# A two-layer graph network on one core: the node map's writes, the second layer's update and one copy change their places

## The chip, the cores and the metric

The kernel runs on one core of a Trainium2 chip. The metric is the device time of one execution in microseconds; three runs of the kernel before gave 1245.46, 1247.26 and 1251.21, median 1247.26.

## What is computed

50,000 nodes with 128 features each, 12,500 edges (sorted by their target) with 128 features each, all float32. Both layers normalize the nodes and add their result to them:

```
h = relu(layernorm(x))
# layer 0
u = segment_sum(h[src], dst) + segment_sum(edge_attr, dst)
out = relu(u @ W1 + b1) @ W2 + b2 + h
x = x + layernorm(out) * gamma + beta
h = relu(layernorm(x))
# layer 1; edge_index = (src, dst)
messages = silu(concat([h[src], edge_attr]) @ mw1 + mb1)
agg = segment_sum(messages, dst)
x = x + h + silu(concat([h, agg]) @ uw1 + ub1) @ uw2 + ub2
```

A node that is no edge's target has u = 0 and agg = 0. The kernel computes every node as if it were such a node (dense work) and then overwrites the targets' rows.

## The kernel before

**Tiles and ticks.** A tile has 896 rows (7 groups of 128). There are 56 dense tiles (all nodes), 14 source tiles (for each edge its source node's row) and 14 destination tiles (its target's row). `plan` gives the order, one tile q for each tick: ticks 0 to 22 hold the 14 source tiles with 9 dense ones among them, 23 to 26 are dense, 27 to 54 take destination and dense tiles by turns, 55 to 83 are dense. Every engine's program is written out tick by tick, and a tile passes through it in stages: in tick s VectorE takes the statistics of tile s, ScalarE normalizes it (L927, the first pass), VectorE adds layer 0's constant row and takes statistics of tile s-2, ScalarE's second pass (L948) normalizes that one, VectorE finishes x1 of tile s-4 and ScalarE's third pass (L1000) makes its h1. VectorE computes all scales of a tick in a chain of small instructions (L1205 at the start of its tick, L1221 at the end of the chain); ScalarE's tick waits for the chain of the next one.

**Dense tiles** go on: PE transposes h1 (L1118), VectorE copies that from PSUM (L1311, h1T), PE multiplies it by uw1 (L1148, called u here), ScalarE applies silu (L983), PE forms the result (L405, L1101, L1105) and VectorE adds x1 (L1304); SyncE stores it (L767).

**Source tiles**: SyncE loads the edge features, PE transposes them (L1085), ScalarE copies them (L958), PE adds the transposed h (L1074), VectorE scans over them in order of the targets (L299), which gives the segment sums. **Destination tiles** load these sums (uT) and go through W1 and W2 in four chunks: PE product (L1054), ScalarE relu (L939, hidden), PE product (L1065). Their h1 goes to HBM twice, as rows and transposed (L1317 copies it, L761 stores it).

**POOL (GpSimd)** issues every gather and scatter, seven indirect transfers for a tile: the rows of x for source and destination tiles, three ticks ahead (L844, which waits until the buffer's last tile has passed ScalarE); the map from node to edge row, written in the source ticks (L861) and read in the destination ticks (L877, L904); the message's replacement rows (L897); the final scatter of the targets' rows (L527).

**Messages** of edge tile i run from tick MSG0 + i = 59 + i on (SyncE loads, POOL gathers one tick later, PE and ScalarE two and three later, store in the fourth, scan in the fifth). **The update** of edge tile i runs from tick UPD0 + i = 79 + i on: SyncE loads the summed messages (L435), h1 transposed (L438) and x1 (L441), PE's product follows in the next tick (L480, L481), ScalarE's silu (L468), PE's output in the second (L493, L497), VectorE's addition in the third (L458), the store in the fourth, POOL's load in the fifth (L513) and its scatter in the sixth, once the dense stores of these rows are done.

Buffers are reused: the lists MT, MMASK, MSUM and UA, UHT, UYS name old tiles for new uses. A branch on a flag holds a slow way for unsorted edges; it isn't taken here.

Of the kernel before, what the change touches and what calls it, by code (L numbers as in the profile page):

```python
# [37 lines left out]
G = 7  # L38
GR = G * P
# [12 lines left out]
def plan(n_edge_groups, n_dense_groups):  # L52
# [10 lines left out]
    msg = len(first + gap + second) + 4  # L63
    return kinds, [], len(first), msg, msg + n_edge_groups + 6
# [18 lines left out]
def gnn_program(nc, x, e, src_t, dst_t, prev_t, keys, after, ident, edge_no, edge_row, w1, b1, w2, b2, gamma, beta,  # L83
# [13 lines left out]
    MEET1 = MSG0 + NG + 6  # L97
    TICKS = max(UPD0 + NG + 7, NQ + 9)
    LAST_DST = max(q for q in range(NQ) if kinds[q] == DST)
# [64 lines left out]
    with ctx:  # L164
# [252 lines left out]
        UA = [UT[0][:], UT[1][:], SUM[0][:], SUM[1][:]]  # L417
        UHT = [HTD[0][:], HTD[1][:], VT[0][:], VT[1][:]]
# [155 lines left out]
        def sums_sync(sp, layer):  # L574
            source = (vt_d, mt_d)[layer]
            with sp.If(flagged(sp)):
# [8 lines left out]
                sp.wait_ge(targets[layer], NG * 32)  # L585

# [19 lines left out]
        def sums_vector(dve, layer):  # L606
            with dve.If(flagged(dve)):
# [14 lines left out]
                dve.wait_ge(sums_done[layer], NG)  # L622

# [76 lines left out]
        def _(sp):  # L700
# [9 lines left out]
            def step(t):  # L710
# [58 lines left out]
                if there:  # L769
                    if n == 0:  # L770
# [38 lines left out]
            def meet1():  # L809
                for n in range(4):  # L810
                    sp.wait_ge(msg_stored[n], 16 * ((NG - n + 3) // 4))
                    sp.wait_ge(msum_stored[n], 16 * ((NG - n + 3) // 4))
                sums_sync(sp, 1)

            run(sp, step, -3, TICKS, loops, {0: lambda: leaders_sync(sp), MEET: meet, MEET1: meet1})

        @block.gpsimd
        def _(pool):
# [11 lines left out]
            def step(t):  # L830
# [537 lines left out]
```

## Time and profile before

| | us |
|---|---|
| median of 3 runs | 1247.26 |
| the profiled execution | 1251.65 |
| its span | 1249.4 |
| busy: PE, VectorE, ScalarE, POOL | 804.4, 989.4, 851.3, 745.7 |
| mean granted TensorE clock | 0.821 |

The page's slices show the course:

```profile
DVE  3676987878999889999999999999999998752100
ACT  0356686657789878999999878888877777552100
POOL 5788887887347756777777104777771000555674
PEclk9855666556669999999999857799998878999955
```

Each digit is the busy share of a fortieth of the span (31.2 us) in tenths; the last line is the clock granted to TensorE, in tenths of full speed. The first third holds the source tiles, the next the destination tiles, then come messages beside dense tiles; POOL stands still twice; at the end POOL's scatters run alone. Where a line holds several waits, the profile names what came last.

### The profile page before, as it was taken

How to read it: one execution, taken by the hardware profiler on the slowest of the kernel's cores; microseconds unless marked ns; L12 is line 12 of the kernel's file. 1: busy time of each engine (PE TensorE's matmuls, PEld its weight loads, DVE VectorE, ACT ScalarE, POOL GpSimd, SP SyncE). 2: the span in 40 equal slices, each digit the busy share in tenths (PEclk: the TensorE clock that was granted, in tenths of full speed). 3: DMA queues.
4: the chain of work that ended last, by engine and by line, in shares of the span. 5: the costliest groups of instructions: out<-in, count | busy, mean ns of one | idle time of the engine just before them, and what ended most of it. 6: DMA issues, size and time to landing. Idle time of an engine off the chain costs nothing. (4 is left out here: it accounts for less than half of the span.)

```text
span 1249.4 us, 14237 instructions
## 1 busy us (share of the span) xinstructions
PE 804.4 (64%) x3728; PEld 514.5 (41%) x3728; DVE 989.4 (79%) x2425; ACT 851.3 (68%) x1948; POOL 745.7 (60%) x808
## 2 busy tenths in 40 slices
PE   1211333333448998898998755888868778899900
PEld 1111222222225675565565523454544445556600
DVE  3676987878999889999999999999999998752100
ACT  0356686657789878999999878888877777552100
POOL 5788887887347756777777104777771000555674
PEclk9855666556669999999999857799998878999955
DMA  5467454535342323443433426476774365776631
GB/s 154 105 163 210 142 151 140 188 126 191 118 152 89 100 105 108 146 161 110 168 136 104 162 103 205 158 240 250 248 274 159 135 208 189 229 232 220 241 99 43
DMA packets 77614, 201.84 MB, mean 162 GB/s; under 512 B 20429, under 2 KB 23366, under 8 KB 77532
## 3 DMA queue, kind: packets, MB, share of 16 engines
q1 hardware_dynamic: 57596, 174.99, 41.6%
q0 software_dynamic: 19936, 25.93, 7.6%
q8 instruction: 30, 0.49, 0.2%
q14 instruction: 52, 0.43, 0.1%
HBM read 110.54 MB, written 96.64 MB: 166 GB/s over the span
## 5 line engine op out<-in xcount | busy, mean ns | idle before, releaser
L927 ACT ACTIVATE work<-x_in,minus_mean_rstd,rstd 128x128 f32<-128x128 f32 x588 | 234.9, 482 | 122.0 <-DVE minus_mean_rstd L1221 122.0
L844 POOL DMA_INDIRECT x_in<-in_x,gather_index x196 | 225.3, 1149 | 61.8 <-issue 61.8
L1148 PE MATMUL ps<-h1T,UW 128*128 128x512 f32 x224 | 133.6, 733 | 161.6 <-DVE h1T L1311 161.6
L1000 ACT ACTIVATE h<-x,minus_mean_rstd,rstd 128x128 f32<-128x128 f32 x588 | 234.7, 484 | 0.0
L948 ACT ACTIVATE work<-work,minus_mean_rstd,rstd 128x128 f32<-128x128 f32 x588 | 234.3, 482 | 0.0
L287 DVE BATCH_NORM_STATS2 stats<-x_in 128x6 f32<-128x256 f32 x336 | 141.1, 423 | 40.3 <-DMA x_in<-in_x,gather_index 40.3
L897 POOL DMA_INDIRECT msg_h<-h_dst_scratch,gather_index x98 | 125.3, 1278 | 29.3 <-issue 29.3
L1148 PEld LDWEIGHTS ps<-h1T,UW 128*128 128x128 f32 x224 | 48.9, 240 | 220.3 <-DVE h1T L1311 180.8
L983 ACT ACTIVATE silu<-ps,UB 128x896 f32<-128x896 f32 x56 | 56.2, 1003 | 121.0 <-PE ps L1148 103.2
L877 POOL DMA_INDIRECT map_value<-slot_of_node_scratch,map_index x98 | 114.7, 1170 | 33.0 <-issue 33.0
L861 POOL DMA_INDIRECT slot_of_node_scratch<-map_value,map_index x98 | 116.9, 1193 | 27.8 <-issue 27.8
L287 DVE BATCH_NORM_STATS2 stats<-work 128x6 f32<-128x256 f32 x336 | 125.9, 415 | 0.0
L287 DVE BATCH_NORM_STATS2 stats<-x 128x6 f32<-128x256 f32 x336 | 119.2, 417 | 2.9
L1074 PE MATMUL ps<-ident,work 128*128 128x128 f32 x98 | 24.6, 429 | 138.2 <-ACT hidden L958 138.2
L1054 PE MATMUL ps<-uT,W 128*128 128x512 f32 x224 | 100.0, 570 | 18.5 <-ACT hidden L939 18.5
L1105 PEld LDWEIGHTS ps<-UW,silu 128*128 128x128 f32 x784 | 100.7, 199 | 16.2 <-issue 2.4
L1101 PE MATMUL ps<-h,ident 128*128 128x512 f32 x224 | 105.5, 596 | 0.0
L1304 DVE TENSOR_TENSOR y<-ps,x 128x896 f32<-128x896 f32 x56 | 60.6, 1082 | 56.4 <-PE ps L1105 52.0
L1105 PE MATMUL ps<-UW,silu 128*128 128x128 f32 x784 | 100.3, 282 | 0.0
L1065 PE MATMUL ps<-W,hidden 128*128 128x128 f32 x784 | 93.5, 277 | 0.0
L1065 PEld LDWEIGHTS ps<-W,hidden 128*128 128x128 f32 x784 | 89.7, 192 | 5.2 <-issue 5.2
L1258 DVE TENSOR_TENSOR x_beta<-x_in,beta_row 128x896 f32<-128x896 f32 x84 | 90.9, 1082 | 0.0
(131 smaller groups left out, 1465.3 us busy)
## 6 DMA issues: line engine op xcount, KB each, us to landing
x_in<-in_x SPq DMA_DIRECT2D x56, 448.0 KB, 4.6
out<-y SPq DMA_DIRECT2D x56, 448.0 KB
same_key_row<-same_key_scratch SPq DMA_DIRECT2D x22, 448.0 KB, 6.4
sumT_scratch<-sumT SPq DMA_DIRECT2D x22, 448.0 KB, 6.1
uT<-sumT_scratch SPq DMA_DIRECT2D x22, 448.0 KB, 4.6
e_in<-in_e SPq DMA_DIRECT2D x14, 448.0 KB, 5.4
eT_scratch<-hidden SPq DMA_DIRECT2D x14, 448.0 KB, 3.7
vT_scratch<-vT SPq DMA_DIRECT2D x14, 448.0 KB, 4.0
```

Of the source, the lines that this page charges most:

```text
L287: return dve.bn_stats(st[:, which, 2 * j:2 * j + 2, :].rearrange("p t k -> p (t k)"), paired(rows, j))
L844: pool.indirect_dma_start(out=X[(s + 3) % 4][:, u, :], out_offset=None, in_=x, in_offset=bass.IndirectOffsetOnAxis(ap=IX[n % 2][:, u:u + 1 ...
L861: pool.indirect_dma_start(out=slot_d, out_offset=bass.IndirectOffsetOnAxis(ap=MX[n % 2][:, u:u + 1], axis=0), in_=MV[n % 2][:, u:u + 1], i ...
L877: pool.indirect_dma_start(out=MV[n % 2][:, u:u + 1], out_offset=None, in_=slot_d, in_offset=bass.IndirectOffsetOnAxis(ap=MX[n % 2][:, u:u ...
L897: pool.indirect_dma_start(out=MH[n % 4][:, u, :], out_offset=None, in_=hd_d, in_offset=bass.IndirectOffsetOnAxis(ap=IX[n % 2][:, u:u + 1], ...
L927: ins = act.activation(W[s % 4][:, u, :], X[s % 4][:, u, :], ACT.Relu, bias=nb[:, 0, u:u + 1], scale=rs[:, 0, u:u + 1])
L948: ins = act.activation(W[(s - 2) % 4][:, u, :], W[(s - 2) % 4][:, u, :], ACT.Identity, bias=nb[:, 1, u:u + 1], scale=rs[:, 1, u:u + 1])
L1000: ins = act.activation(H1[q % 2][:, u, :], Z[q % 4][:, u, :], ACT.Relu, bias=nb[:, 2, u:u + 1], scale=rs[:, 2, u:u + 1])
L1065: ins = pe.matmul(PS[3][:, u * P:(u + 1) * P], HD[:, c, u * P:(u + 1) * P], W2[:, c, :], start=False, stop=(c == HC - 1), skip_group_check ...
L1101: pe.matmul(PS[2][:, lo:hi], ID[:], flat(H1[(s - 6) % 2])[:, lo:hi], start=False, stop=False, skip_group_check=True)
L1105: ins = pe.matmul(PS[2][:, u * P:(u + 1) * P], S1[n % 2][:, u, :], U2[:], start=False, stop=True, skip_group_check=True)
L1148: ins = pe.matmul(PS[0][:, lo:hi], UW[:, 0, :], flat(HT[number(s - 5) % 2])[:, lo:hi], start=True, stop=True)
```

## The change

1. The map of source tile n is no longer written by POOL in the tick of that tile, but in the n-th dense tick (SLOTS): ticks 2, 5, 7, 10, 12, 15, 17, 20, 22, 23, 24, 25, and the last two both in tick 26.
2. Messages start at tick 57 instead of 59, the update at tick 73 instead of 79. The program has 94 ticks instead of 100. The update's tiles lie in other buffers (those of the messages' masks and products), and SyncE's loads are split: h1 transposed in the update's first tick, summed messages and x1 two ticks later, each with waits for what leaves the buffer.
3. ScalarE copies the transposed h1 of a dense tile instead of VectorE, between its first and second pass; in ticks where hidden chunks run (`full`), behind the second pass.

```diff
-    msg = len(first + gap + second) + 4
-    return kinds, [], len(first), msg, msg + n_edge_groups + 6
+    msg = len(first + gap + second) + 2
+    return kinds, [], len(first), msg, msg + n_edge_groups + 2
...
+    SLOTS = {}
+    for q in range(NQ):
+        if kinds[q] == DENSE and len(SLOTS) < NG - 1:
+            SLOTS[q] = [len(SLOTS)]
+    SLOTS[max(SLOTS)].append(NG - 1)
...
-        UA = [UT[0][:], UT[1][:], SUM[0][:], SUM[1][:]]
-        UHT = [HTD[0][:], HTD[1][:], VT[0][:], VT[1][:]]
+        UA = [MMASK[(NG + k) % 4] for k in range(4)]
+        UHT = [MT[(NG + k) % 4] for k in range(4)]
...
         def update_sync(sp, t):
             i, n, there = update(t)
-            if not there:
-                return
-            if n == 0:
-                sp.wait_ge(msum_done, NG)
-            if n >= 4:
-                sp.wait_ge(um_done, i - 3)
-            sp.dma_start(UA[n % 4], sum_d[1, i]).then_inc(ua_in[n % 4], 16)
-            if n >= 4:
-                sp.wait_ge(uy_mm, i - 3)
-            sp.dma_start(UHT[n % 4], ht_d[i]).then_inc(uh_in[n % 4], 16)
-            if n >= 4:
-                sp.wait_ge(uy_done, i - 3)
-            sp.dma_start(UZ[n % 4][:], group_rows(zd_d, i * GR)).then_inc(uz_in[n % 4], 16)
+            if there:
...
+                if n >= 4:
+                    sp.wait_ge(uy_mm, i - 3)
+                else:
+                    k = NG - 4 + n
+                    sp.wait_ge(msum_done, k + 1)
+                    sp.wait_ge(msg_stored[k % 4], 16 * (k // 4 + 1))
+                sp.dma_start(UHT[n % 4], ht_d[i]).then_inc(uh_in[n % 4], 16)
+            i, n, there = update(t, 2)
+            if there:
+                if n >= 4:
+                    sp.wait_ge(um_done, i - 3)
+                else:
+                    sp.wait_ge(msum_done, NG - 3 + n)
+                sp.wait_ge(msum_stored[n % 4], ring4(n))
+                sp.dma_start(UA[n % 4], sum_d[1, i]).then_inc(ua_in[n % 4], 16)
+                if n >= 4:
+                    sp.wait_ge(uy_done, i - 3)
+                else:
+                    sp.wait_ge(mt_done, NG)
+                sp.dma_start(UZ[n % 4][:], group_rows(zd_d, i * GR)).then_inc(uz_in[n % 4], 16)
...
-                if is_kind(s, SRC):
-
-                    n = number(s)
-                    if s == 0:
+                for n in SLOTS.get(s, ()):
+                    if n == 0:
...
+                def transposed():
+                    n = number(s - 5)
+                    act.wait_ge(t_done, n + 1)
+                    if n >= 2:
+                        act.wait_ge(u_done, n - 1)
+                    act.copy(flat(HT[n % 2]), PS[0][:, 0:GR]).then_inc(ht_done, 1)
+
+                full = is_kind(s, DST) or is_kind(s + 1, DST)
                 if is_kind(s + 1, DST):
                     hidden(2, -1)
+                if is_kind(s - 5, DENSE) and not full:
+                    transposed()
...
+                if is_kind(s - 5, DENSE) and full:
+                    transposed()
...
-                if is_kind(s - 6, DENSE):
-                    n = number(s - 6)
-                    dve.wait_ge(t_done, t.at(lambda q: number(q) + 1, 6))
-                    if n >= 2:
-                        dve.wait_ge(u_done, t.at(lambda q: number(q) - 1, 6))
-                    dve.tensor_copy(flat(HT[n % 2]), PS[0][:, 0:GR]).then_inc(ht_done, 1)
```

The rest of the diff suits the branch that isn't taken to the new buffers and moves it by a few ticks.

**POOL from source to destination tiles.** Before, from the last map write on (line numbers of the kernel before; `slot_of_node_scratch` is the map):

```order
L861 DMA slot_of_node_scratch<-map_value,map_index 50000x1 x7
L837 COPY gather_index<-dst_gather_index 128x7
L410 TENSOR_TENSOR sink<-ones 1x1
L844 DMA x_in<-in_x,gather_index 128x128 x7
L837 COPY gather_index<-dst_gather_index 128x7
L410 TENSOR_TENSOR sink<-ones 1x1
L844 DMA x_in<-in_x,gather_index 128x128 x7
L871 COPY map_index<-src_index 128x7
```

Now, from the tenth map write on (line numbers of the changed kernel: L871 is the gather, L886 the map write):

```order
L886 DMA slot_of_node_scratch<-map_value,map_index 50000x1 x7
L864 COPY gather_index<-dst_gather_index 128x7
L416 TENSOR_TENSOR sink<-ones 1x1
L871 DMA x_in<-in_x,gather_index 128x128 x7
L881 COPY map_index<-leader_index 128x7
L882 COPY map_value<-edge_row_in_scratch 128x7
L416 TENSOR_TENSOR sink<-ones 1x1
L886 DMA slot_of_node_scratch<-map_value,map_index 50000x1 x7
L881 COPY map_index<-leader_index 128x7
L882 COPY map_value<-edge_row_in_scratch 128x7
L416 TENSOR_TENSOR sink<-ones 1x1
L886 DMA slot_of_node_scratch<-map_value,map_index 50000x1 x7
```

Four map writes now stand behind the first gather for a destination tile, two of them ahead of the second such gather.

**ScalarE in two ticks of the destination stage**, before, the first with four activations between its passes and the next:

```order
L927 ACTIVATE work<-x_in,minus_mean_rstd,rstd 128x128 x7
L948 ACTIVATE work<-work,minus_mean_rstd,rstd 128x128 x7
L939 ACTIVATE hidden<-ps,B 128x896
L983 ACTIVATE silu<-ps,UB 128x896
L939 ACTIVATE hidden<-ps,B 128x896
L1000 ACTIVATE h_1<-x_1,minus_mean_rstd,rstd 128x128 x7
```

and now (L952, L983 and L1037 are the three passes, L972 the copy, L964 hidden, L1020 silu):

```order
L952 ACTIVATE work<-x_in,minus_mean_rstd,rstd 128x128 x7
L983 ACTIVATE work<-work,minus_mean_rstd,rstd 128x128 x7
L972 COPY h1T<-ps 128x896
L964 ACTIVATE hidden<-ps,B 128x896
L1020 ACTIVATE silu<-ps,UB 128x896
L964 ACTIVATE hidden<-ps,B 128x896
L1037 ACTIVATE h_1<-x_1,minus_mean_rstd,rstd 128x128 x7
```

The copy has come in between the second pass and the first hidden chunk.

**SyncE at the start of the update**, before (L717 loads x, L435, L438 and L441 load for the update):

```order
L717 DMA x_in<-in_x 128x896
L767 DMA out<-y 128x896
L435 DMA uT<-sumT_scratch 128x896
L438 DMA h1T_dst<-h1T_dst_scratch 128x896
L441 DMA msg_h<-x_dst_scratch 128x896
```

and now in the first tick with all three (L743 loads x, L822 stores a message sum, L446 loads h1 transposed for one update, L454 and L459 load sums and x1 for the one two before):

```order
L743 DMA x_in<-in_x 128x896
L793 DMA out<-y 128x896
L822 DMA sumT_scratch<-sumT 128x896
L446 DMA vT<-h1T_dst_scratch 128x896
L454 DMA uT<-sumT_scratch 128x896
L459 DMA msg_h<-x_dst_scratch 128x896
```

The load of the sums has moved from the tick ahead of PE's product to the tick behind the one in which that product stands.

## Rows read from the trace of the kernel before

**Rows 1.** Busy us of each engine in stretches between tick starts.

```profile
core 0: us, PE busy (x) PEld busy (x) DVE busy (x) ACT busy (x) POOL busy (x), PEclk, DMA share, GB/s
113.45:326.54 213.09, 80.92 (x312) 54.75 (x312) 169.14 (x411) 143.42 (x341) 170.23 (x178) 0.60 0.50 160
...
446.53:702.07 255.54, 229.81 (x1235) 152.00 (x1233) 235.88 (x607) 228.40 (x515) 182.96 (x197) 0.99 0.39 136
702.07:790.72 88.65, 51.55 (x183) 29.85 (x183) 86.34 (x223) 70.46 (x176) 21.59 (x23) 0.65 0.44 155
790.72:962.23 171.51, 138.57 (x590) 83.24 (x590) 169.55 (x377) 140.94 (x314) 113.15 (x104) 0.93 0.68 233
```

**Rows 2.** Groups by line: busy, mean ns of one | idle before.

```profile
L844 POOL DMA_INDIRECT x_in<-in_x,gather_index x196 | 225.3, 1149 | 61.8 <-issue 61.8
L861 POOL DMA_INDIRECT slot_of_node_scratch<-map_value,map_index x98 | 116.9, 1193 | 27.8 <-issue 27.8
L1311 DVE COPY h1T<-ps 128x896 f32<-128x896 f32 x56 | 60.5, 1079 | 18.8 <-PE ps L1118 18.8
L973 ACT COPY hidden<-ps 128x896 f32<-128x896 f32 x14 | 12.5, 891 | 0.0
```

**Rows 3.** Timeline, ticks 10 and 11: start, us, engine, line [idle before].

```profile
156.61 2.80 ACT L927 ACTIVATE work<-x_in,minus_mean_rstd,rstd 128x128 f32<-128x128 f32 x7 [4.91 <-DVE minus_mean_rstd L1221]
...
162.94 1.76 PE L1074 MATMUL ps<-ident,work 128*128 128x128 f32 x7 [10.64 <-ACT hidden L958]
...
164.79 2.08 DVE L299 TENSOR_TENSOR_SCAN sumT<-same_key_row,sumT,ps 128x896 f32<-128x896 f32 x1 [2.17 <-issue]
...
170.50 2.80 ACT L927 ACTIVATE work<-x_in,minus_mean_rstd,rstd 128x128 f32<-128x128 f32 x7 [4.11 <-DVE minus_mean_rstd L1221]
...
174.81 0.17 DVE L1205 TENSOR_SCALAR chain<-stats 128x21 f32<-128x21 f32 x1
```

**Rows 4.** Timeline of POOL ahead of the destination tiles.

```profile
351.56 0.18 POOL L410 TENSOR_TENSOR sink<-ones 1x1 f32<-1x1 f32 x1 [24.96 <-ACT work L927]
...
370.91 0.18 POOL L410 TENSOR_TENSOR sink<-ones 1x1 f32<-1x1 f32 x1 [7.84 <-ACT work L927]
...
402.13 1.00 POOL L844 DMA_INDIRECT x_in<-in_x,gather_index  x1 [0.30 <-issue]
```

**Rows 5.** Timeline of one period of two ticks in the destination stage.

```profile
629.28 2.80 ACT L927 ACTIVATE work<-x_in,minus_mean_rstd,rstd 128x128 f32<-128x128 f32 x7 [1.02 <-DVE minus_mean_rstd L1221]
...
633.73 1.77 PE L1148 MATMUL ps<-h1T,UW 128*128 128x512 f32 x4 [0.72 <-DVE h1T L1311]
...
634.68 0.98 ACT L939 ACTIVATE hidden<-ps,B 128x896 f32<-128x896 f32 x1
...
637.53 1.01 ACT L939 ACTIVATE hidden<-ps,B 128x896 f32<-128x896 f32 x1 [0.97 <-PE ps L1054]
...
638.59 1.77 PE L1054 MATMUL ps<-uT,W 128*128 128x512 f32 x4 [1.10 <-ACT hidden L939]
...
644.13 1.09 DVE L1304 TENSOR_TENSOR y<-ps,x 128x896 f32<-128x896 f32 x1 [1.19 <-PE ps L1105]
...
652.11 1.26 ACT L927 ACTIVATE work<-x_in,minus_mean_rstd,rstd 128x128 f32<-128x128 f32 x3 [1.02 <-DVE minus_mean_rstd L1221]
```

**Rows 6.** Timeline of a message tick, PE.

```profile
882.43 2.50 PE L1148 MATMUL ps<-h1T,UW 128*128 128x512 f32 x4 [3.37 <-DVE h1T L1311]
```

**Rows 7.** Timeline of update ticks and of the last scatter group.

```profile
1104.53 1.08 DVE L458 TENSOR_TENSOR e_in<-ps,msg_h 128x896 f32<-128x896 f32 x1
...
1112.50 0.58 POOL L513 DMA_DIRECT2D e_in<-y_dst_scratch  x1 [3.24 <-DMA y_dst_scratch<-e_in]
...
1116.95 1.09 DVE L1311 COPY h1T<-ps 128x896 f32<-128x896 f32 x1 [2.63 <-PE ps L1118]
1117.96 1.08 DVE L458 TENSOR_TENSOR e_in<-ps,msg_h 128x896 f32<-128x896 f32 x1
...
1228.60 0.24 POOL L519 COPY gather_index<-leader_index 128x7 int32<-128x7 int32 x1
```

**Rows 8.** Timeline of SyncE's queue in an early update tick.

```profile
1020.97 0.33 SPq L717 DMA_DIRECT2D x_in<-in_x  x1
```

**Rows 9.** DMA issues by line: KB each, median us to landing.

```profile
sumT<-sumT_scratch SPq DMA_DIRECT2D x6, 448.0 KB, 5.3
```

More of the change, by code:

```diff
@@ L96, in gnn_program @@
     MEET = src_span + 1
-    MEET1 = MSG0 + NG + 6
+    MEET1 = MSG0 + NG + 3
     TICKS = max(UPD0 + NG + 7, NQ + 9)
+    SLOTS = {}
[3 more added lines that the diff above has]
+    SLOTS[max(SLOTS)].append(NG - 1)
+    assert max(SLOTS) < min(q for q in range(NQ) if kinds[q] == DST)
     LAST_DST = max(q for q in range(NQ) if kinds[q] == DST)
@@ L428, in update_sync @@
             i, n, there = update(t)
-            if not there:
-                return
-            if n == 0:
-                sp.wait_ge(msum_done, NG)
-            if n >= 4:
-                sp.wait_ge(um_done, i - 3)
-            sp.dma_start(UA[n % 4], sum_d[1, i]).then_inc(ua_in[n % 4], 16)
-            if n >= 4:
-                sp.wait_ge(uy_mm, i - 3)
-            sp.dma_start(UHT[n % 4], ht_d[i]).then_inc(uh_in[n % 4], 16)
-            if n >= 4:
-                sp.wait_ge(uy_done, i - 3)
-            sp.dma_start(UZ[n % 4][:], group_rows(zd_d, i * GR)).then_inc(uz_in[n % 4], 16)
+            if there:
+                if n == 0:
+                    for k in range(2):
+                        sp.wait_ge(htd_stored[k], 16 * (NG // 2))
+                        sp.wait_ge(zd_stored[k], 16 * (NG // 2))
+                if n >= 4:
[18 more added lines that the diff above has]
+                sp.dma_start(UZ[n % 4][:], group_rows(zd_d, i * GR)).then_inc(uz_in[n % 4], 16)
         def update_store(sp, t):
@@ L585, in sums_sync @@
                 sp.wait_ge(targets[layer], NG * 32)
+                if layer == 1:
+                    sp.dma_start(MSUM[(NG - 2) % 4], sum_d[1, NG - 2]).then_inc(targets[layer], 16)
+                    sp.dma_start(MT[(NG - 1) % 4], sum_d[1, NG - 1]).then_inc(targets[layer], 16)
+                    sp.wait_ge(targets[layer], NG * 32 + 32)
         def sums_pe(pe, layer):
@@ L622, in sums_vector @@
                 dve.wait_ge(sums_done[layer], NG)
+                if layer == 1:
+                    dve.wait_ge(targets[layer], NG * 32 + 32)
+                    dve.memset(MMASK[(NG - 1) % 4], 0.0).then_inc(sums_done[layer], 1)
+                    dve.wait_ge(sums_done[layer], NG + 1)
         def setup_vector(dve):
@@ L811, in meet1 @@
                     sp.wait_ge(msg_stored[n], 16 * ((NG - n + 3) // 4))
-                    sp.wait_ge(msum_stored[n], 16 * ((NG - n + 3) // 4))
+                sp.wait_ge(msum_done, NG - 1)
+                for n in (NG - 5, NG - 4, NG - 3):
+                    sp.wait_ge(msum_stored[n % 4], ring4(n))
                 sums_sync(sp, 1)
-            run(sp, step, -3, TICKS, loops, {0: lambda: leaders_sync(sp), MEET: meet, MEET1: meet1})
+            run(sp, step, -3, TICKS, loops, {0: lambda: leaders_sync(sp), MEET: meet, MEET1 + 1: meet1})
         @block.gpsimd
```

10 lines of the change are left out of this document (5 added, 5 removed).

## Prediction

> **What bounds the kernel now.** The page comes first: no engine is full over the span (VectorE 79%), and the chain of waits is no help, as it holds one line of POOL's scatters. So I cut the span by stages, at the first instruction of VectorE's ticks: its per-tile code L1205 runs once a tick, and the starts of ticks 8, 23, 33, 55, 63 and 76 are 113.45, 326.54, 446.53, 702.07, 790.72 and 962.23 [rows 1]. (A stage without a row of its own lies between its neighbours' ends.) The reader is to see five regimes.
>
> Ticks 8 to 23, source tiles: 14.2 us a tick, VectorE busy 169 of 213, POOL 170 in calls and, with the pauses between calls, without a break. A gather of seven calls costs 7 x (1.149 + 0.315) = 10.2, a map seven times 1.193 + 0.284 = 10.3 [rows 2], each with its copies about 11. There are three of each in five ticks. Ticks 33 to 55, a destination and a dense tile by turns: PE, VectorE and ScalarE each about 90% busy, POOL 72%. Ticks 55 to 76: VectorE 170 of 172 us in the message stage, PE waiting for its copy. Then dense and update together, 13.43 a tick. Last, POOL's scatters alone, to 1249.4.
>
> **The profiled execution** took 1251.65 for its span of 1249.4, so 2.25 lie around it; the median of the runs is 1247.26, 0.9965 of it. I sum the span and convert at the end. A difference under 0.5% is no change here.
>
> **Part 1, the map in dense ticks.** No call goes or comes: 14 maps stay, of which 9 lie in dense ticks among the source tiles and 5 behind them. With three gathers and two maps POOL needs 55 to 57 us for five ticks, where it took 71. But another loop is next: the scan of a source tile waits for PE's transposes, these for ScalarE's copy behind two passes. From a tile's first pass (156.61) to its scan (164.79) it is 8.2, from that scan to the next first pass 5.7 (170.50), so two source tiles in a row cost 13.9 [rows 3]. Across a dense tick: 9.0 to the end of the tick (10.0 less the copy that leaves VectorE, 164.79 to 174.81), some 7 until ScalarE is free to begin the pass, 8.2 again, together 24.4 (estimate from these rows). Five ticks hold one of the first and two of the second: 62.7. Three such periods are 188 for the 213 of before. Ahead of them about 5 come from the fourth source gather, which no longer has a map before it (bounds 0 and 10.3). Tick 23 starts at 296, 30 earlier.
>
> **What POOL still owes then.** Five maps are left, and POOL keeps its order: the first destination gather waits for ScalarE's first pass of tile 23, and maps 10 to 13 stand behind it. Before, POOL had put out the gather for tick 31 at 403.1, after idling 25.0, 7.8 (and 0.9) for ScalarE [rows 4]. The work ahead of that gather is the same, 403.1 - 33.7 = 369.4; its new idle time I estimate as 23 among the source ticks, where gathers wait for the pass of the tile four before, 20 ahead of the first destination gather, and 3 until the maps have landed. The gather is out at 415 and landed at 418. VectorE would be at tick 31 near 388: it stalls some 30 us. Tick 31's rest (9) and tick 32 (12) put tick 33 at 439, where before it was 446.5. So of 30 us only 7 or 8 remain. Bounds: no idle time at all (tick 33 at 410, VectorE's own pace) and the old order's time (446).
>
> The Trainium skill (GPSIMD Engine Reference, Key points) says that GpSimd shares its SBUF interfaces with VectorE and contends with its instructions of two SBUF inputs; by that, a denser VectorE would stretch POOL's groups. If it did so by a tenth over the 14 maps and 17 gathers up to tick 33, that would add some 30 us there. The trace speaks against it: with VectorE 79% busy a group takes 11, and from tick 33 to 55, where it is 92% busy, POOL's two groups of a pair take 183 / 11 = 16.6 in calls and about 4.3 of pauses, 21 in all [rows 1]. I take nothing for it.
>
> **Part 2, ScalarE copies.** The copy costs VectorE 1.08 (start to start 1.0) and ScalarE 0.89 [rows 2]. What it brings hangs on the stage.
>
> *Destination and dense tiles (ticks 33 to 55).* The period of two ticks is one closed chain, each link without slack [rows 5]: ScalarE's first pass 629.28; second pass; hidden chunk 0 at 634.68; PE's chunk 1 behind it; ScalarE's chunk 1 at 637.53 after waiting 0.97 for PE; PE's chunk 2 at 638.59 after waiting 1.10; dense product; VectorE's addition at 644.13 after waiting 1.19; its other copy, the chain of the next tick, and the first pass again at 652.11. That is 22.83. VectorE's copy is not in it, as it ends before the wait of 1.19. In the new order the copy stands behind the second pass and ahead of chunk 0, and PE's product u, L1148 (633.73, 1.8 long), waits for it, with chunk 1 behind. So: passes 5.4, copy 0.94, u 1.77, chunk 1 1.81, and ScalarE's chunk 1 starts 9.9 after the first pass where it was 8.25. The period grows by 1.67 to 24.5. Eleven periods: 269.5, and tick 55 starts at 708.5, 6 later than before. Bounds: 0 (if PE's u had slack that the rows don't show), and 2.7 a pair if the whole copy and u's full wait come in. I take 1.67, as every link has its row.
>
> *Ticks 55 to 63.* Eight ticks of 11.1. Four lose VectorE's copy, but ScalarE with the copy, a silu waiting for a slow u, and three passes needs about 10.7 in a dense tick. Messages now start two ticks earlier and two of their scans (2.1 each) fall in here, with a hold of about 3 while POOL's first message gathers arrive. -4 +4.2... nearly even: 88, tick 63 at 796.5.
>
> *Message stage.* VectorE was the bound (13.19 a tick), PE waited 3.4 for its copy [rows 6]. Less 1.0 makes 12.2. ScalarE then has 8.1 of passes, two copies, two silus, near 12.0, and the loop PE transposes, copy, second pass, message copy, message product, dense product comes to 12.3. I take 12.5 as they don't mesh for nothing, 3 more once: 13 ticks are 165.5 and tick 76 starts at 962, as before (bounds 12.2 and 13.2 a tick, 159 to 175).
>
> **Part 3, the update six ticks earlier.** Before, ticks 78 to 82 hold neither messages nor updates, and update i is added in tick 82 + i; now in tick 76 + i. This is the real gain. All 14 updates then run beside dense tiles. Such a tick was 13.43 (1104.53 to 1117.96), a PE round with a wait of 2.63 of VectorE for PE inside [rows 7]. ScalarE copying instead saves about 0.2: 13.2. For the first six the new place of the loads decides: SyncE now issues the aggregate's load of update n one tick after its h1 load, behind that tick's x load, which waits for ScalarE's first pass (before, x load 1020.97, update loads right behind [rows 8]). First pass 6.0 into the tick, x load 2.8 later, three to four issues 1.8, landing 5.3 [rows 9]: 15.9. Then PE's update product 3.6, dense product 3.8, update output 3.2, addition 1.1: 27.6 for two ticks, 13.8 each. From 76: 6 x 13.85 + 8 x 13.2 = 189, last addition at 1151. Bounds 13.2 and 14.8 a tick (185 and 207).
>
> Behind it: POOL's load 8.0 after the addition's start, so 6.9 after its end (1104.53 to 1112.50), the scatter of group 12 about 10.5, then the last group and the end of the program, 1249.4 - 1228.6 = 20.8 [rows 7]: 38.2. POOL isn't the bound, since it needs 10.5 a group and gets one each 13.2. The last dense tile's sum follows the last update's by some 7 us, so its store lands before the last group's scatter. A start-up hitch adds 3 (before, tick 82 had one of 4).
>
> **Sum.** 962 + 189 + 38.2 + 3 = 1192; with 2.25 it is 1194, times 0.9965 1190 us, 4.6% faster. Per part: map -7.5, copy +13.5 in the destination stage and -6 in the message stage, early update -57.
>
> **Rivals.** *A. No lengthening among destination tiles.* If PE can slip u into its waits, the period stays 22.8 and POOL's stall is shorter: -18 and up to -12, 1162. For it: PE waits 2.0 of each 22.8. Against: the waits are all before the very links in question.
> *B. ScalarE takes VectorE's place.* It has 8.1 of passes a tick and now every copy. If the message tick stays at 13.2, and update ticks reach 14.2 because ScalarE and PE wait for each other, +10 and +12: 1212. For it: silu waits for PE in most ticks. Against: ScalarE is busy 141 of 172 there [rows 1], so it has room for 12 copies of 0.9.
> *C. PE's clock falls (slower than before).* The pair's closed chain holds about 9 us of PE work. The granted clock was 0.99 there with PE busy 230 of 256, 0.93 at 139 of 172, and 0.65 at 52 of 89 [rows 1]. A period of 24.5 spreads PE thinner, 230 / 11 of 24.5, 85% busy. At the lower level, 1.2 GHz, those 9 us double: 33 a pair, +95 over eleven, 1285, slower. It decides from about 5 us a pair, a granted clock near 0.75. For it: each stage with emptier PE has the lower clock. Against: the message stage at 81% still had 0.93.
> *D. The update doesn't get ahead*, its loads held by SyncE's queue for all 14 or by buffers that the messages free (each load now waits for the last scans): half of part 3 goes, about 1220, or nearly all of it if ticks 74 to 76 jam.
>
> **Chances.** Forecast 0.50 (1172 to 1208), A 0.18, B 0.17 with the milder D, C 0.08, no measurable change (harsh D) 0.07 with half of it just faster. Eight in ten: 1152 to 1228. Faster by over 0.5% 0.87, within 0.05, slower 0.08.
>
> **What would show it.** Right: tick 23 near 296, no gap in the scan loop shorter than 13.9, VectorE waiting once for an indirect gather at tick 31 (20 to 35 us), pairs of 24.5 with the y addition waiting 3 to 4 for PE, message ticks 12.2 to 12.7, first scatter near 1000, the last addition near 1151. Wrong: pairs of 22.8 or over 26, no stall at 31, a granted clock under 0.9 from tick 33 to 55, or POOL's scatters back to back from the start.

## The result and the profile after

The changed kernel took 1215.77 us (median of four runs, 1211.17 to 1219.65), the one before 1246.44 beside it: ratio 0.9745, 95% interval 0.9702 to 0.9788. So it is 2.5% faster, where the forecast was 4.6% (1190). The profiled execution took 1211.17 for a span of 1208.6, the shortest of the four. Its stages can be set against the forecast's span of 1192. Gains in medians and in profiled spans are not the same: for the kernels below they differ by up to 12 us (experiment 2).

These are the stages of the changed kernel, cut as in [rows 1] at the starts of ticks 8, 23, 33, 55, 63, 76, 82 and 88 (the line of VectorE's chain that marks a tick is now L1242):

```profile
core 0: us, PE busy (x) PEld busy (x) DVE busy (x) ACT busy (x) POOL busy (x), PEclk, DMA share, GB/s
107.61:297.71 190.10, 83.44 (x312) 56.10 (x312) 164.08 (x406) 148.15 (x347) 142.70 (x149) 0.61 0.58 179
297.71:435.67 137.96, 86.55 (x412) 55.29 (x413) 100.98 (x268) 107.07 (x243) 90.81 (x101) 0.81 0.29 87
435.67:710.02 274.35, 231.16 (x1244) 154.91 (x1242) 225.69 (x595) 237.22 (x524) 188.07 (x206) 0.98 0.37 127
710.02:804.22 94.20, 53.73 (x205) 31.93 (x205) 83.94 (x218) 76.00 (x181) 32.27 (x33) 0.71 0.50 178
804.22:968.40 164.18, 137.14 (x588) 81.95 (x588) 158.40 (x366) 152.79 (x333) 105.64 (x93) 0.96 0.71 241
968.40:1068.14 99.74, 77.97 (x368) 48.01 (x368) 68.04 (x169) 61.93 (x138) 23.35 (x30) 0.92 0.61 214
1068.14:1147.64 79.50, 73.44 (x372) 47.34 (x372) 57.53 (x141) 56.52 (x124) 62.14 (x68) 1.00 0.73 242
```

Set against the forecast, stage by stage:

| stage | forecast | measured | difference |
|---|---|---|---|
| start of tick 23 | 296 | 297.7 | +1.7 |
| ticks 23 to 33 | 143 | 138.0 | -5.0 |
| ticks 33 to 55 | 269.5 | 274.4 | +4.9 |
| ticks 55 to 63 | 88 | 94.2 | +6.2 |
| ticks 63 to 76 | 165.5 | 164.2 | -1.3 |
| ticks 76 to 82 | 83.1 | 99.7 | **+16.6** |
| tick 82 to the last addition (1173.19) | 105.6 | 105.1 | -0.5 |
| last addition to the end, with the hitch of 3 | 41.2 | 35.4 | -5.8 |

The differences add up to 16.8, the gap between 1192 and 1208.6 up to rounding. The seven smaller ones cancel (12.8 one way, 12.6 the other), which is luck. What is left is one stage of six ticks. The windows show what kind of time it is: in ticks 76 to 82 no engine is above 78% busy, and DMA is at 61%, below the 73% of the ticks behind it, which hold the same work for PE (x368 and x372) and take 13.2 each. So each tick waits for something that the tick before it sets off: a ring of waits, which experiments 1 and 7 test.

**One slow tick.** In the timelines of the changed kernel the columns are start, duration, engine, line. SyncE's queue first:

```profile
998.65 0.33 SPq L743 DMA_DIRECT2D x_in<-in_x  x1
999.03 0.43 SPq L793 DMA_DIRECT2D out<-y  x1
999.50 0.43 SPq L446 DMA_DIRECT2D h1T_dst<-h1T_dst_scratch  x1
1000.03 1.00 SPq L454 DMA_DIRECT2D same_key_row<-sumT_scratch  x1
```

then ScalarE and PE in the same tick:

```profile
994.93 1.01 ACT L486 ACTIVATE hidden<-ps,UB 128x896 f32<-128x896 f32 x1 [1.50 <-PE ps L499]
...
995.84 2.79 ACT L952 ACTIVATE work<-x_in,minus_mean_rstd,rstd 128x128 f32<-128x128 f32 x7
...
1006.77 1.10 PE L498 MATMUL ps<-vT,UW 128*128 128x512 f32 x2 [1.65 <-issue]
...
1010.05 1.01 ACT L486 ACTIVATE hidden<-ps,UB 128x896 f32<-128x896 f32 x1 [0.47 <-PE ps L499]
...
1010.96 2.40 ACT L952 ACTIVATE work<-x_in,minus_mean_rstd,rstd 128x128 f32<-128x128 f32 x6
```

The ring reads: ScalarE's first pass (995.84, 2.8) lets SyncE issue the x load (998.65), the aggregate's load goes out behind it (1000.03), it lands and PE's update product starts 6.7 later (1006.77). It takes 3.2, ScalarE's update silu follows (1010.05), and the next first pass is queued behind that silu (1010.96). 2.8 + 1.4 + 6.7 + 3.2 + 1.0 is 15.1, the length of this tick. The profile gives only "issue" as releaser of L498; in the kernel this product waits for its loads and for the silu before it, and experiment 1 shows that it is the load. The last x load is issued at 1047.02; from tick 82 there is none left for SyncE to wait with, and the ticks fall to 13.2.

The longer of the slow ticks have the same ring with longer parts. In tick 80:

```profile
1031.06 0.94 SPq L454 DMA_DIRECT2D uT<-sumT_scratch  x1
...
1038.32 1.93 PE L498 MATMUL ps<-h1T_dst,UW 128*128 128x512 f32 x2 [2.17 <-issue]
```

The load came 7.3 after its issue, and the product took 5.0 (silu at 1043.30), as its first matmuls ran near the lower of TensorE's two levels (granted clock 0.54 from 1038.32 to 1042.00): 2.8 + 1.4 + 7.3 + 5.0 + 0.9 is 17.4, the 17.34 of this tick up to rounding.

**Where the copy shows.** The groups of the page for it and the two that wait, busy, mean ns | idle before:

```profile
L1185 PE MATMUL ps<-h1T,UW 128*128 128x512 f32 x224 | 122.7, 679 | 122.6 <-ACT h1T L972 122.4
...
L1341 DVE TENSOR_TENSOR y<-ps,x 128x896 f32<-128x896 f32 x56 | 60.6, 1082 | 114.6 <-PE ps L1142 101.0
...
L972 ACT COPY h1T<-ps 128x896 f32<-128x896 f32 x56 | 49.8, 890 | 57.4 <-PE ps L1155 35.9
```

The copy's own price is as forecast, 890 ns where VectorE's took 1079 [rows 2]. In the destination stage this is what became of the chain of [rows 5]:

```profile
639.28 0.88 ACT L972 COPY h1T<-ps 128x896 f32<-128x896 f32 x1
...
640.22 1.77 PE L1185 MATMUL ps<-h1T,UW 128*128 128x512 f32 x4 [2.61 <-ACT h1T L972]
...
643.53 1.01 ACT L964 ACTIVATE hidden<-ps,B 128x896 f32<-128x896 f32 x1 [0.50 <-PE ps L1091]
...
650.14 1.09 DVE L1341 TENSOR_TENSOR y<-ps,x 128x896 f32<-128x896 f32 x1 [3.39 <-issue]
```

PE's product u waits 2.61 for the copy where it waited 0.72, and VectorE's addition 3.39 where it waited 1.19. A pair of ticks takes 24.23 (14.76 and 9.47).

**The stall at tick 31.** VectorE is at tick 31 at 393.22 and waits for POOL's gather, whose calls end at 409.35:

```profile
393.22 0.18 DVE L1242 TENSOR_SCALAR chain<-stats 128x21 f32<-128x21 f32 x1
...
410.85 0.43 DVE L293 BATCH_NORM_STATS2 stats<-x_in 128x6 f32<-128x256 f32 x1 [17.02 <-DMA x_in<-in_x,gather_index]
```

### The profile page after: what moved, and what is told of

The parts are those of the page before. It is cut to its first block and busy times, and to the rows that moved or that the text cites. A ratio compares the mean times of both kernels' runs of the same rounds, so it can differ in the third digit from the quotient of the medians.

```text
span 1208.6 us, 14254 instructions
## 1 busy us (share of the span) xinstructions
PE 792.5 (66%) x3728; PEld 510.7 (42%) x3728; DVE 937.0 (78%) x2369; ACT 896.4 (74%) x2004; POOL 748.1 (62%) x808
## 5 line engine op out<-in xcount | busy, mean ns | idle before, releaser
L952 ACT ACTIVATE work<-x_in,minus_mean_rstd,rstd 128x128 f32<-128x128 f32 x588 | 235.0, 482 | 121.1 <-DVE minus_mean_rstd L1258 121.0
L871 POOL DMA_INDIRECT x_in<-in_x,gather_index x196 | 218.7, 1116 | 60.0 <-issue 60.0
L1037 ACT ACTIVATE h<-x,minus_mean_rstd,rstd 128x128 f32<-128x128 f32 x588 | 234.8, 486 | 0.0
L983 ACT ACTIVATE work<-work,minus_mean_rstd,rstd 128x128 f32<-128x128 f32 x588 | 234.7, 483 | 0.0
L1185 PE MATMUL ps<-h1T,UW 128*128 128x512 f32 x224 | 122.7, 679 | 122.6 <-ACT h1T L972 122.4
L886 POOL DMA_INDIRECT slot_of_node_scratch<-map_value,map_index x98 | 123.1, 1256 | 27.8 <-issue 27.8
L922 POOL DMA_INDIRECT msg_h<-h_dst_scratch,gather_index x98 | 121.2, 1236 | 27.9 <-issue 27.9
L902 POOL DMA_INDIRECT map_value<-slot_of_node_scratch,map_index x98 | 111.6, 1139 | 33.1 <-issue 33.1
L1185 PEld LDWEIGHTS ps<-h1T,UW 128*128 128x128 f32 x224 | 45.9, 227 | 178.1 <-ACT h1T L972 142.4
L1142 PEld LDWEIGHTS ps<-UW,silu 128*128 128x128 f32 x784 | 97.7, 194 | 15.9 <-issue 1.8
L1142 PE MATMUL ps<-UW,silu 128*128 128x128 f32 x784 | 97.4, 277 | 0.0
L1298 DVE TENSOR_TENSOR work<-work,gamma_row 128x896 f32<-128x896 f32 x84 | 91.0, 1083 | 4.8 <-ACT work L983 4.7
L972 ACT COPY h1T<-ps 128x896 f32<-128x896 f32 x56 | 49.8, 890 | 57.4 <-PE ps L1155 35.9
```

The costliest lines, as they stand in the source:

```text
L871: pool.indirect_dma_start(out=X[(s + 3) % 4][:, u, :], out_offset=None, in_=x, in_offset=bass.IndirectOffsetOnAxis(ap=IX[n % 2][:, u:u + 1 ...
L886: pool.indirect_dma_start(out=slot_d, out_offset=bass.IndirectOffsetOnAxis(ap=MX[n % 2][:, u:u + 1], axis=0), in_=MV[n % 2][:, u:u + 1], i ...
L902: pool.indirect_dma_start(out=MV[n % 2][:, u:u + 1], out_offset=None, in_=slot_d, in_offset=bass.IndirectOffsetOnAxis(ap=MX[n % 2][:, u:u ...
L922: pool.indirect_dma_start(out=MH[n % 4][:, u, :], out_offset=None, in_=hd_d, in_offset=bass.IndirectOffsetOnAxis(ap=IX[n % 2][:, u:u + 1], ...
L952: ins = act.activation(W[s % 4][:, u, :], X[s % 4][:, u, :], ACT.Relu, bias=nb[:, 0, u:u + 1], scale=rs[:, 0, u:u + 1])
L983: ins = act.activation(W[(s - 2) % 4][:, u, :], W[(s - 2) % 4][:, u, :], ACT.Identity, bias=nb[:, 1, u:u + 1], scale=rs[:, 1, u:u + 1])
```

## The experiments

"After" is the changed kernel, and each experiment is an edit of it unless said otherwise. Times are medians of four runs, ratios are to the kernel before, and tick starts are those of each profiled run.

**1. The update's loads ahead of the x load.**

```diff
 def step(t):
     s = t.s
+    update_sync(sp, t)
     if is_kind(s + 3, DENSE):
         if s >= 1:
             sp.wait_ge(h_done, t.at(lambda q: q + 1, 1))
...
-    update_sync(sp, t)
     update_store(sp, t)
```

> The changed kernel, but SyncE issues the update's loads at the start of its step, ahead of the x load that waits for ScalarE's first pass, and not at its end. Theory: ticks 76 to 81 (99.7 us, 16.6 each) are one closed loop of ScalarE's first pass 2.8, SyncE's issues 1.4, landing of the aggregate 6.7, PE's update product 3.2, ScalarE's update silu 1.0, back to the first pass. With the loads ahead, the ring is open: those six ticks take the 13.3 each of the ticks behind them, 80 in all, PE's update product no longer waits for a load, and the kernel ends 17 to 20 earlier, near 1197. Rival 1, contention of transfers (x loads, stores and update loads in the same ticks stretch the landing): some of it stays, ticks of 14.5 to 15.5, gain 6 to 12. Rival 2, ScalarE and PE wait for each other because of ScalarE's copy: ticks stay at 16 to 17, 1216.

1190.13, ratio 0.9531 (0.9511 to 0.9551). Its ticks 76 to 82, by the window and one tick's product:

```profile
972.09:1049.83 77.74, 72.49 (x368) 46.69 (x366) 67.60 (x169) 61.55 (x138) 25.74 (x30) 0.99 0.72 256
```

```profile
996.72 1.31 SPq L454 DMA_DIRECT2D same_key_row<-sumT_scratch  x1
...
999.22 1.02 PE L498 MATMUL ps<-vT,UW 128*128 128x512 f32 x2
```

77.7 us for the 99.7 of after, with the same instructions and *more* bytes a second (256 GB/s, 214 before the edit). The product has no wait left: it starts 2.5 after an issue that serves the next tick. That shows the cause. Had contention of transfers made the stage long, some of it would have stayed; and ScalarE's copy is still in place, so its rival falls too. The gain in the profiled span is 18.0, inside the expected 17 to 20; in the medians it is 25.6, more than was expected.

**2. VectorE keeps the copy beside destination chunks.** The copy behind the second pass is taken out, and VectorE gets:

```diff
+    if is_kind(s - 6, DENSE) and (is_kind(s - 1, DST) or is_kind(s, DST)):
...
+        dve.tensor_copy(flat(HT[n % 2]), PS[0][:, 0:GR]).then_inc(ht_done, 1)
```

> The changed kernel, but VectorE keeps the copy of a dense tile's transposed h1 in the ticks that hold destination chunks (it stays with ScalarE elsewhere). Theory: the copy on ScalarE is what lengthens the closed chain of a destination and a dense tick, so the pair falls from 24.2 back to 22.8, ticks 33 to 55 from 274 to 259 (11 x 1.4 = 15 less), and the kernel to about 1201. Tick 33 itself stays near 436, since POOL's gather sets it. Rival: the pair is longer for another reason (the two ScalarE passes and PE's clock of 0.98): it stays above 24, 1216. Second rival: VectorE, which takes 11 copies of 1.0 back, becomes the bound at 23.5 a pair, half of the gain.

1192.63, ratio 0.9545 (0.9521 to 0.9570). Pairs are 22.83 again:

```profile
435.10:692.51 257.41, 230.99 (x1235) 152.51 (x1233) 236.21 (x607) 228.42 (x515) 193.25 (x205) 0.99 0.39 135
```

17 us less in ticks 33 to 55 (15 expected), and VectorE, busy 236 of 257, is not the bound at 23.5 a pair. In medians the kernel gains 23. The profiled execution, the longest of its four, is only 10.9 shorter than that of after, since the slow ticks grew to 109.4 in it. Tick 79 and the product in it show how:

```profile
1002.15:1021.95 19.80, 15.46 (x62) 8.89 (x62) 11.33 (x30) 10.88 (x25) 7.95 (x10) 0.83 0.52 169
```

```profile
1007.97 2.04 PE L498 MATMUL ps<-vT,UW 128*128 128x512 f32 x2 [3.34 <-issue]
...
1014.24 1.01 ACT L486 ACTIVATE hidden<-ps,UB 128x896 f32<-128x896 f32 x1 [5.15 <-PE ps L499]
```

After 3.34 of idle time the update product took 6.2 (1007.97 to 1014.2) where it took 3.2; the granted clock of that stretch is 0.52, so it ran at TensorE's lower level, 1.2 GHz, and it stands in the ring. Its load, issued at 1000.27, also took 7.7 and not 6.7. So the ring's length isn't fixed: the six ticks took 99.7, 99.8, 102.0, 102.9, 104.8 and 109.4 in the profiled runs of the six kernels that keep it (after, experiments 5, 3, 4, 10 and 2).

**3. The maps back in source ticks,** the first part alone undone: `for n in SLOTS.get(s, ())` is `if is_kind(s, SRC)` again.

> The changed kernel with its first part alone undone: the map of group n goes out in source tick n again. Theory (what the dense ticks save among the source tiles is mostly given back, since five maps then stand ahead of the destination gathers): tick 23 goes from 298 back to 325 or 327, the stall of VectorE at tick 31 (27.4 long in the changed kernel) goes, tick 33 starts at 444 to 448 where it was 436, and the end is 8 to 12 later, about 1225. Rival: the whole 29 us of tick 23 reach the end, 1244.

1222.73 (1225 expected), ratio 0.9792 (0.9758 to 0.9825), 7 slower than after. The two intervals overlap; the ticks leave no doubt:

```profile
113.00:321.62 208.62, 82.10 (x312) 55.34 (x312) 164.48 (x405) 149.72 (x351) 167.01 (x173) 0.60 0.52 163
321.62:444.11 122.49, 86.94 (x412) 55.80 (x413) 100.70 (x269) 105.31 (x239) 68.99 (x72) 0.85 0.30 98
```

Tick 23 is 23.9 later than in after, tick 33 only 8.4. Two thirds of what the dense ticks save is given back by the five maps that stand ahead of destination gathers. Tick 23 came at 321.6 and not at 325 or 327: against the 326.5 of before, some 5 us went with ScalarE's copy, which the expectation of this run had left out (the forecast had counted 1.0 for it in each of its longer gaps).

**4. The copy between ScalarE's passes** in every tick:

```diff
-    full = is_kind(s, DST) or is_kind(s + 1, DST)
+    full = False
```

> The changed kernel, but ScalarE copies the dense tile's transposed h1 between its two passes in every tick, also beside destination chunks. PE's transposes end at 658.8 in the pair read, ScalarE's first pass at 660.9, so the copy would wait for nothing, and PE's product u would be done before chunk 1 wants PE. Theory (of the 1.4 by which the pair grew, 0.9 is ScalarE's own time in the chain and the rest PE's product u ahead of chunk 1): the pair falls from 24.23 to 23.7 or 23.8, ticks 33 to 55 by 5 or 6, the kernel to about 1210. Rival (it is all PE's u): the pair is back at 22.8, 1201. Second rival (PE's products are issued in a fixed order and u waits all the same): 24.2, 1216.

1201.10, ratio 0.9608 (0.9573 to 0.9644). Pairs are 14.16 + 9.47 = 23.63, the 23.7 of the first theory:

```profile
653.91 1.77 PE L1185 MATMUL ps<-h1T,UW 128*128 128x512 f32 x4
...
657.51 1.77 PE L1091 MATMUL ps<-uT,W 128*128 128x512 f32 x4 [1.83 <-ACT hidden L964]
```

u no longer waits, and chunk 1 waits for ScalarE alone. So 0.8 of the pair's 1.4 is ScalarE's copy in the chain, and 0.6 was u behind it. Ticks 33 to 55 lose 11 where 5 or 6 were expected, since ticks 35 and 45, which took 17.6 and 16.5 in after, are of the usual length here. The kernel ends 9 below the 1210 expected.

**5. Maps 10 and 11 ahead of the first destination gather.** The loop that fills SLOTS is replaced by:

```diff
+    SLOTS = {q: [i] for i, q in enumerate((2, 5, 7, 10, 12, 15, 17, 20, 22))}
+    SLOTS.update({23: [9, 10, 11], 25: [12], 26: [13]})
```

> The changed kernel, but maps 10 and 11 go out in tick 23's step, ahead of the first destination gather (in whose wait of 22.7 for ScalarE POOL is idle), map 12 in step 25 and map 13 in step 26 behind the second destination gather. Theory (VectorE's stall at tick 31 is POOL's order: two maps of 11 done in idle time bring the gather of tick 31 from landing at 409 to landing near 388, when VectorE is there at 393): tick 31 shrinks from 27.4 to 9 or 10, tick 33 starts at 416 to 420, the end comes 15 to 18 earlier, about 1199. Rival: the maps delay the first destination gathers by as much (the idle time is needed for their landing), tick 27 or 29 stalls instead, gain 0 to 5.

1198.38, ratio 0.9604 (0.9582 to 0.9626), the 1199 expected. Tick 31 has no stall here; VectorE waits only 3.10 for PE in it:

```profile
393.54 0.18 DVE L1239 TENSOR_SCALAR chain<-stats 128x21 f32<-128x21 f32 x1
...
406.99 0.18 DVE L1239 TENSOR_SCALAR chain<-stats 128x21 f32<-128x21 f32 x1
```

It took 13.45 and not the 9 or 10 expected (that is the length before, too), and tick 33 starts at 422.1, a little later than the range of 416 to 420. Neither of ticks 27 and 29 stalls, so the two maps did fit into POOL's idle time.

**6. The three together** (edits 1, 2 and 5).

> The changed kernel with three of the edits tried: update loads at the start of SyncE's step, VectorE keeps the copy beside destination chunks, maps 10 and 11 ahead of the first destination gather. If their causes are apart, the gains add: 1215.8 less 25.7, 23.2 and 17.4 is 1149.5. By the ticks of the profiled runs the sum is smaller: 22.0 (ticks 76 to 81), 17 (pairs) and 13.5 (tick 33), so 1163. Rival: with the pairs shorter and VectorE earlier at tick 31, POOL becomes the bound again somewhere between ticks 27 and 35 and a third of the maps' gain goes: 1170.

1154.77, ratio 0.9247 (0.9219 to 0.9274), between the two sums. The span is 55.0 shorter than after's: 12.0 up to tick 33, 16.3 up to 55, 4.2 up to 76, 22.6 up to 82. The causes are apart. Of the maps' 13.5 a little is lost: tick 31 takes 18.0, as VectorE comes there 3 us earlier than in experiment 5 and POOL's gather ends 5 us later (395.95 for 391.34).

**7. The aggregate's load right behind the x load,** ahead of the stores; it still waits for the first pass. `update_sums` is that load, taken out of `update_sync`:

```diff
                     sp.dma_start(X[(s + 3) % 4][:], group_rows(x, t.at(dense_row, -3))).then_inc(x_loaded[(s + 3) % 4], 16)
+                update_sums(sp, t)
```

> The changed kernel, but SyncE issues the update's load of the aggregate right behind the x load, ahead of the stores and of the h1 and x1 loads; it still waits for ScalarE's first pass. A measure of the loop. Theory: what stands between the x load and this load (a y store and an h1 load 1.0 us, two more stores in some ticks) leaves the loop, and its transfer goes ahead of theirs: ticks 76 to 81 lose 1.0 to 2.5 each, 99.7 becomes 85 to 94, and the kernel ends 6 to 15 earlier, 1201 to 1210. If the h1 load, now behind, lands last, the loop loses less than 0.5 a tick and nothing is gained (1214 to 1217). Rival (ScalarE and PE wait for each other): no change either, but with PE's update product waiting for ScalarE and not for a load.

1197.58, ratio 0.9574 (0.9542 to 0.9605); 3 better than the best expected.

```profile
971.36:1056.04 84.68, 74.45 (x368) 46.82 (x368) 68.11 (x170) 61.53 (x138) 24.14 (x28) 0.98 0.71 249
```

```profile
997.31 0.38 SPq L463 DMA_DIRECT2D same_key_row<-sumT_scratch  x1
...
1002.20 1.10 PE L502 MATMUL ps<-vT,UW 128*128 128x512 f32 x2
```

PE did not wait for this load. Where it did in this run, the load was later:

```profile
1045.05 1.10 PE L502 MATMUL ps<-h1T_dst,UW 128*128 128x512 f32 x2 [1.75 <-issue]
```

Two queue places forward, 1.0 us in issue time, go with 2.5 less a tick. The load that came 6.1 to 7.3 after its issue in after is there in under 4.9 in the tick shown, and in 5.8 and 6.5 in two others (1010.77 to 1016.59, 1038.57 to 1045.05), with two transfers of 448 KB no longer ahead of it. So it lands about 1 us sooner after its issue. What is left of the 2.5 fits the clock: beside the first product, two of the six ran partly at the lower level in after, 1.6 longer each, and none here. The three shares were not tried apart. The Trainium skill (DMA: Bandwidth & Descriptors, Queues, rings and completion order) has it that SyncE's transfers sit in one ring on each DMA engine and that their descriptors are consumed in the ring's order. This trace agrees in so far as the load lands sooner from the earlier place.

**8. The updates four ticks later,** `msg + n_edge_groups + 6` for `+ 2`.

> The changed kernel with its updates starting four ticks later (tick 77 and not 73), all else kept: four of the six ticks of the third part undone. Theory: ticks 76 to 79 then hold neither messages nor updates and take 11.3 each (45), 80 and 81 are of the slow loop (32), tick 82 starts near 1046 and not 1068, but POOL's first scatter comes in tick 83 (1059) and not in tick 79 (1018), and from there POOL's groups run back to back as they did before (170 us from the start of its first scatter's tick to the end): 1229, 14 later. So the early update is worth some 3.5 us a tick, because its own first six ticks pay 3 us each. Rival (each tick is worth the 9.5 us that the forecast gave, 57 for six): 1254.

1238.99, ratio 0.9913 (0.9893 to 0.9934): 23 slower than after, between the 1229 expected and the rival's 1254. Ticks 76 to 80, 80 to 82 and 82 to 88:

```profile
970.64:1011.62 40.98, 30.52 (x120) 18.06 (x120) 40.57 (x110) 36.75 (x86) 0.00 (x0) 0.81 0.36 122
1011.62:1049.51 37.89, 29.34 (x124) 17.14 (x124) 22.66 (x58) 21.29 (x49) 0.59 (x1) 0.82 0.59 207
1049.51:1129.01 79.50, 73.44 (x372) 47.31 (x372) 57.23 (x140) 56.54 (x124) 46.75 (x56) 1.00 0.69 228
```

The empty ticks take 10.25 (11.3 expected), the two in the ring 19 (16 expected, at a clock of 0.82), and from tick 83 POOL's first scatters were expected back to back; they came one group per 13.2, as the additions do. So the expectation had POOL's pace wrong. The early update is worth 23 to 29 us (medians, spans) for four ticks, 6 to 7 each.

**9. Experiment 6 with POOL's reads of the map two ticks later** (`is_kind(s, DST)` is `is_kind(s - 2, DST)`, the copy that follows `s - 3`), so that the gather for tick 31 stands ahead of the first read.

> The kernel with the three edits together (1154.8), and POOL's read of the map for a destination tile two ticks later, so that the gather for tick 31 stands ahead of the first read. There tick 31 still took 18.0, VectorE waiting for a gather that landed at 396 where it came at 390. Theory (POOL's order is all that holds tick 31): the gather lands near 386, tick 31 takes 13.5, tick 33 starts at 419 and not 424, and the end comes 4 to 5 earlier, near 1150; more (8) if ticks 33 and 35 (17.5 and 14.3, where a pair's longer tick is 12.55 later) shrink too. Rival: the reads that are put off land on the gathers of ticks 33 and 35 instead, and the end stays at 1155.

1148.11, ratio 0.9183 (0.9151 to 0.9215). Tick 31 took 13.45, tick 33 starts at 416.92, and the span is 7.3 shorter than that of experiment 6:

```profile
297.41:416.92 119.51, 84.27 (x421) 55.32 (x422) 106.47 (x274) 103.44 (x238) 96.20 (x98) 0.86 0.33 101
```

Ticks 33 and 35 shrank a little as well (16.3 and 14.0). This is the fastest kernel of the study, 8.2% ahead of the one before.

**10. The copy undone,** the second part alone: VectorE copies in every tick.

> The changed kernel with its second part alone undone: VectorE copies the dense tile's transposed h1 in every tick, as before. Theory (ScalarE's copy costs 1.4 in each pair and gives 0.96 in each message tick): pairs of 22.8 (ticks 33 to 55 17 shorter), message ticks of 13.2 and not 12.29 (13 longer over ticks 63 to 76), tick 23 up to 5 later, update ticks of 13.4 behind tick 82 (1 longer): 1212 to 1222, the second part as a whole worth nothing. Rival (the copy on ScalarE also makes the slow ticks 76 to 81): these fall from 16.6 to 13.5 and the kernel to about 1200.

1218.58, ratio 0.9747 (0.9727 to 0.9767), as after (0.9745). Ticks 33 to 55 are 257.1 (17 less); the slow ticks, and the message stage ahead of them:

```profile
971.52:1076.29 104.77, 85.11 (x374) 50.63 (x375) 74.04 (x175) 60.50 (x138) 27.23 (x33) 0.90 0.59 203
792.16:971.52 179.36, 141.62 (x584) 84.19 (x584) 171.59 (x378) 140.38 (x314) 109.10 (x94) 0.92 0.64 221
```

Message ticks are 13.2 to 13.8 again, and the stage takes 15 more (2.4 of it in tick 74, 19.2 where after has 16.7). The second part as a whole is worth nothing that can be measured, and the slow ticks stay without it: the rival is out a second time.

## Why the prediction came out as it did

**The step that failed: the update's first six ticks.** The prediction saw the new place of the load ("behind that tick's x load, which waits for ScalarE's first pass") and priced its parts: x load, issues 1.8, landing 5.3. But it closed them into "27.6 for two ticks, 13.8 each", by way of PE's dense product, the update output and VectorE's addition. The closed ring is another: from the update product straight to ScalarE's update silu, behind which the next first pass is queued. That is one tick long, 15.1 with a landing of 6.7 in place of 5.3. Measured were 15.1 to 18.1 a tick, 16.6 in the mean, outside the bounds of 13.2 to 14.8. The last addition came at 1173 for 1151 and POOL's first scatter at 1027 for 1000. The text had asked what waits for the load; it had not asked what is queued behind the instruction that waits for the product. Experiments 1 and 7 show the ring by opening and by shortening it.

**Part 1** held: tick 23 at 297.7 (296), one stall of VectorE at tick 31, of 17.0 and so a little under the 20 to 35, for a gather out at 409 and not 415, and tick 33 at 435.7 (439), by itself worth 7 in medians and 10.7 in spans (7.5). Its reason held as well (experiments 3, 5, 9). The scans of source tiles came 13.9 and 24.5 apart, for 13.9 and 24.4 (the text's 9.0, 7 and 8.2 make 24.2). The Trainium skill (GPSIMD Engine Reference, Key points) has GpSimd share its SBUF interfaces with VectorE and contend with VectorE instructions of two SBUF inputs. The 30 us that the prediction weighed against itself stood on its own assumption of a tenth. No such lengthening is seen: VectorE's busy share rose from 79 to 86% in the source ticks, and between 113 and 297 us of each span POOL's map calls took 1311 ns for 1238 before and its gathers 1027 for 1121, so that a call of either kind took 1173 for 1174.

**Part 2, destination stage.** Pairs of 24.23 for 24.5, so the mechanism and its size held, and experiment 4 splits it: 0.8 for the copy (0.94 forecast) and 0.6 for u (0.7). The pairs' total is 4.9 over, because ticks 33, 35 and 45 took 18.2, 17.6 and 16.5. Rival A is out. **Message stage:** 12.29 for 12.5, 1.0 less than before, and one tick of 16.7 (tick 74), 4.4 over the others where the forecast had 3 once. In tick 74 PE's u took 2.7 for its usual 1.8, after a wait of 2.95 for the copy; no run was spent on it.

**Ticks 55 to 63** were sized 6 short. Tick 55 took 14.3 where 11.2 was usual, with u at half its speed after a wait of 4.1 for the copy, and tick 61 took 15.6: PE's first message transposes waited 9.8 for POOL's gather, for which the forecast had allowed 3. No run was spent on this, though tick 55 is back at 11.2 in experiments 2 and 4.

**Part 3's worth** was put at 57. Four of its six ticks gave 23 to 29 where the same rate would be 38. The ring is the main reason that a run shows: with it open (experiment 1) the kernel ends 18 to 26 earlier.

**The tail** was 35.4 for 38.2, and the hitch of 3 has no place of its own. Of the other rivals, B's price (1212) comes near the result, but not its mechanism: message ticks did not stay at 13.2, and update ticks are 13.24 where no x load is left. C did not come in the stage for which it was written (clock 0.98 from tick 33 to 55). D came nearest: SyncE's queue did hold the loads, though for six ticks and not for all 14, and its milder price was 1220. The result lies outside the 1172 to 1208 of the forecast itself; the wide range of 1152 to 1228 held it because it took in B and D, not because this loss was seen in the sum.

## What to carry to other kernels

When a load is moved behind an issue that waits, follow each engine's queue from the waiting consumer back to the event that releases the issue. Of all closed ways back, the one with most time per tick gives the tick, and it need not be the longest: here a way of 15.1 that closes in one tick came before one of 27.6 that takes two. A wait that recurs each tick is priced as a ring, with the landing taken from ticks that carry the same transfers ahead of it in the queue. And price a saving in time at the next place where the same queue has to pay: POOL's maps taken out of the source ticks came back in front of tick 31, until they were put into POOL's idle time.

## What the chip showed beside that

**TensorE's clock inside single ticks.** Behind some waits of PE the next products run at the lower level, behind equal waits others don't. Two of the slow ticks of the changed kernel, 77 and 80, hold the same 62 matmuls, and so do ticks 45 and 47 with 43 each:

```profile
986.50:1002.64 16.14, 12.48 (x62) 7.81 (x62) 11.32 (x29) 10.88 (x25) 0.00 (x0) 1.00 0.48 165
1033.67:1051.01 17.34, 14.18 (x62) 8.40 (x62) 11.34 (x29) 10.88 (x25) 9.45 (x12) 0.90 0.59 197
...
587.24:603.69 16.45, 12.75 (x43) 6.61 (x43) 11.23 (x28) 13.30 (x29) 12.48 (x14) 0.90 0.35 124
613.16:627.92 14.76, 11.05 (x43) 6.02 (x43) 11.25 (x28) 13.31 (x29) 11.71 (x13) 1.00 0.35 128
```

At 0.90 PE is busy 1.7 longer for the same matmuls, and tick 45 is 1.7 longer than tick 47, as all of it stands in the chain. It happened now and then in kernels whose pairs make PE wait 2.6 for the copy (after, experiments 1, 3, 5, 7, 8) and in no pair past tick 35 of those without that wait (experiments 2, 4, 6, 9, 10). That is the mild form of rival C: not a stage at 1.2 GHz, but single products. The wait of 2.6 alone doesn't bring it: tick 47 has it too (2.61 ahead of u, which then took its usual 1.77), and tick 45 took 2.60 and fell. In the ring the product behind a wait of 2.44 ran at full speed (tick 79, 1022.68), the one behind 2.17 did not (tick 80, 1038.32). What decides it stays open, and ticks 33 and 35, long in most kernels, were not looked into.
